# Reordering the steps of a software-pipelined attention stage on TensorE, ScalarE and VectorE

**Profiler page.** One profiled execution on the slowest core, in us unless ns is written; L12 is line 12 of the kernel. 1 busy time (PEld: TensorE's weight loads), 2 busy tenths in 40 slices (PEclk: granted clock), 3 DMA queues, 4 the chain that ended last, 5 costly groups with the idle time before them and its releaser, 6 DMA issues. The chain is left out here.

```text
span 1651.1 us, 31760 instructions
## 1 busy us (share of the span) xinstructions
PE 1315.2 (80%) x10558; PEld 1072.3 (65%) x10559; DVE 1194.1 (72%) x2042; ACT 829.5 (50%) x1240; POOL 488.4 (30%) x483
## 2 busy tenths in 40 slices
PE   6189999999998629999268999999998499960087
PEld 3178888888897318998247777788887344320066
DVE  3979755566555569965278888888888677999854
ACT  4456433333332316633145555555555466887664
POOL 0236755555543033553121322222224000000000
PEclk9589999999999759999667888888888589985599
DMA  9567422322222656732510000000000100453211
GB/s 326 180 200 230 74 47 50 52 45 48 49 45 27 205 179 184 206 50 29 141 50 10 11 10 10 10 10 10 10 10 1 39 1 0 166 201 142 102 46 58
DMA packets 104262, 134.71 MB, mean 82 GB/s; under 512 B 16625, under 2 KB 88305, under 8 KB 102385
## 3 DMA queue, kind: packets, MB, share of 16 engines
q1 hardware_dynamic: 82672, 103.73, 19.0%
q0 software_dynamic: 21504, 29.83, 10.6%
HBM read 88.43 MB, written 45.11 MB: 81 GB/s over the span
## 5 line engine op out<-in xcount | busy, mean ns | idle before, releaser
L627 ACT ACTIVATE top_x_all<-top_h_ps,top_b1T 128x256 f32<-128x256 f32 x448 | 185.4, 474 | 308.2 <-PE top_h_ps L503 300.6
L501 PE MATMUL top_h_ps<-top_xT_hi,top_w_hi 128*128 128x256 f16 x896 | 245.7, 274 | 0.0
L502 PE MATMUL top_h_ps<-top_xT_lo,top_w_hi 128*128 128x256 f16 x896 | 245.6, 274 | 0.0
L503 PE MATMUL top_h_ps<-top_xT_hi,top_w_lo 128*128 128x256 f16 x896 | 245.6, 274 | 0.0
L519 PE MATMUL top_y_ps<-top_w_hi,top_x_all 128*128 x896 | 244.2, 273 | 0.0
L520 PE MATMUL top_y_ps<-top_w_lo,top_x_all 128*128 x896 | 244.2, 273 | 0.0
L521 PE MATMUL top_y_ps<-top_w_hi,top_x_all 128*128 x896 | 244.2, 273 | 0.0
L816 DVE CAST top_x_all<-top_x_all 128x512 f16<-128x512 f32 x224 | 98.1, 438 | 146.6 <-ACT top_x_all L627 146.6
L818 DVE TENSOR_TENSOR top_x_all<-top_x_all 128x512 f16<-128x512 f32 x224 | 155.6, 694 | 7.7
L355 POOL DMA_INDIRECT x_sum<-top_x_all,top_row_of_slot x56 | 94.5, 1688 | 175.3 <-DVE top_x_all L830 157.5
L1632 PE MATMUL ffn_ps<-ffn_dT_hi,ffn_yT 128*128 128x256 f16 x192 | 53.5, 278 | 107.2 <-DVE ffn_yT L1916 107.2
(11 more groups left out here) (297 smaller groups left out, 3195.7 us busy)
## 6 DMA issues: line engine op xcount, KB each, us to landing
top_staged<-in_L_xattn_W SPq DMA_DIRECT2D x32, 512.0 KB
top_staged<-in_L_ffn_w SPq DMA_DIRECT2D x32, 512.0 KB
up_raw<-ffn_u_all SPq DMA_DIRECT2D x48, 256.0 KB, 2.0
ffn_yT<-up_raw SPq DMA_DIRECT2D x12, 1024.0 KB, 4.8
top_w_lo<-in_ctx SPq DMA_DIRECT2D x4, 1024.0 KB, 9.6
top_x_all<-in_x SPq DMA_DIRECT2D x4, 1024.0 KB, 11.9
x_sum<-top_x_all SPq DMA_DIRECT2D x4, 1024.0 KB, 11.8
normed<-top_w_lo SPq DMA_DIRECT2D x4, 1024.0 KB, 4.6
```

Source lines behind the costliest of these rows:

```text
L501: nc.tensor.matmul(out, hi, xT_hi[p][:, c, :], start=(c == 0), stop=False)
L502: nc.tensor.matmul(out, hi, xT_lo[p][:, c, :], start=False, stop=False)
L503: last = nc.tensor.matmul(out, lo, xT_hi[p][:, c, :], start=False, stop=(c == DC - 1))
L627: last = nc.scalar.activation(h32[:, fc * R:(fc + 1) * R], h_ps[:, b, q * R:(q + 1) * R], ACT.Relu, bias=b1T[:, bass.ds(e * FC + fc, 1)], ...
```

**Old kernel.**

| | before |
|---|---|
| time, median of 3 runs | 1650.94 us (1649.87 to 1651.84) |
| profiled execution | 1652.78 us, span 1651.1 us |
| busy over the span | PE 1315.2 us (80%), DVE 1194.1 us (72%), ACT 829.5 us (50%), POOL 488.4 us (30%) |
| attention, first score product to last | 841.4 us to 1277.5 us |
| within 900 to 1000 us | PE 91.16, DVE 84.61, ACT 57.99, POOL 27.60 us busy; granted TensorE clock 0.88 |
| within 1100 to 1200 us | PE 91.66, DVE 85.33, ACT 56.90, POOL 30.14 us busy; granted TensorE clock 0.86 |

**Computes.**

```python
Q, K, V = proj(q, wq_w, wq_b), proj(k, wk_w, wk_b), proj(v, wv_w, wv_b)   # q: layernorm(x), k and v: context
scores = jnp.einsum('bhqd,bhkd->bhqk', Q, K) / jnp.sqrt(jnp.float32(D_K))
scores = jnp.where(mask == 0, jnp.float32(1e-09), scores)
attn = jax.nn.softmax(scores, axis=-1)
out = jnp.einsum('bhqk,bhkd->bhqd', attn, V)
out = out.transpose(0, 2, 1, 3).reshape(B, S, H * D_K)
return out @ wo_w.T + wo_b
```

**Modification.** On TensorE, `front_products` is cut in two (`front_products`: query product, `front_pairs`: key and value product), and `front_transposes` in two (`query_transposes`, `key_transposes`). The query transposes come ahead of the output product; the input transposes for the batch two ahead come ahead of the key transposes; the value products of the second half end the slot. On ScalarE, `front_high` is cut into `query_high` and `key_high`, and the copy of the transposed inputs works two batches ahead instead of one. On VectorE, `front_bias` is cut into `query_bias` and `key_bias`, the mask is a step of its own, the shift of each half follows its maximum directly, the low part of the inputs is made two batches ahead, and the normalised input three ahead. No instruction is added or dropped in a batch.

```diff
@@ -1092,6 +1092,8 @@
                     mm = nc.tensor.matmul(out, a_lo, wT_hi[:, 0, c, :], start=False, stop=(c == DC - 1))
                 mm.then_inc(s_q[p], 1)
 
+            def front_pairs(m, p, i):
+
                 last(pe, s_kT, m, p)
                 for c in range(DC):
                     a_hi, a_lo = inT_hi[:, 2 + c, :], inT_lo[:, 2 + c, :]
@@ -1100,12 +1102,14 @@
                     mm = nc.tensor.matmul(front[1][:], a_lo, kvT_hi[:, c, :], start=False, stop=(c == DC - 1))
                 mm.then_inc(s_kv[p], 1)
 
-            def front_transposes(m, p, i):
+            def query_transposes(m, p, i):
                 this(pe, s_ql, m, p)
                 for c in range(HC):
                     mm = nc.tensor.transpose(front[0][:].bitcast(F16)[:, c * P:(c + 1) * P],
                                              q_parts[:, 2 * c:2 * c + 2].rearrange("p h k d -> p (h k d)"), ident16[:])
                 mm.then_inc(s_qt[p], 1)
+
+            def key_transposes(m, p, i):
                 this(pe, s_kl, m, p)
                 this(pe, s_v32, m, p)
                 for c in range(HC):
@@ -1161,16 +1165,18 @@
 
             def slot(on):
                 on(scores, 0, 0)
+                on(front_products, 1)
                 on(prob_transposes, -1, 1)
+                on(front_pairs, 1)
                 on(out_transposes, -2)
-                on(front_products, 1)
                 on(value_products, -1, 0)
                 on(scores, 0, 1)
+                on(query_transposes, 1)
+                on(out_product, -2)
                 on(prob_transposes, 0, 0)
-                on(out_product, -2)
-                on(front_transposes, 1)
+                on(front_in, 2)
+                on(key_transposes, 1)
                 on(value_products, -1, 1)
-                on(front_in, 2)
 
             slots(pe, slot)
 
@@ -1197,10 +1203,12 @@
                 this(act, s_tp, m, p)
                 A.activation(inT_hi[:].rearrange("p c t -> p (c t)"), front[0][:], ACT.Copy).then_inc(s_th[p], 1)
 
-            def front_high(m, p, i):
+            def query_high(m, p, i):
                 this(act, s_q32, m, p)
                 q2 = q32[:].rearrange("p (h d) -> p h d", h=H).unsqueeze(2).to_broadcast([P, H, 2, DK])
                 A.activation(q_parts[:, :, 0:2, :], q2, ACT.Copy).then_inc(s_qh[p], 1)
+
+            def key_high(m, p, i):
                 this(act, s_k32, m, p)
                 k2 = k32[:].rearrange("p (h d) -> p h d", h=H).unsqueeze(2).to_broadcast([P, H, 2, DK])
                 A.activation(k_parts[:, :, 0:4:2, :], k2, ACT.Copy).then_inc(s_kh[p], 1)
@@ -1227,13 +1235,14 @@
                 A.activation(oT_hi[:].rearrange("p c t -> p (c t)"), oT_ps[:, 0:D], ACT.Copy).then_inc(s_oh[p], 1)
 
             def slot(on):
-                on(front_in, 1)
                 on(prob_copy, -1, 1)
+                on(query_high, 1)
                 on(out_high, -2)
-                on(front_high, 1)
                 on(exps, 0, 0)
+                on(key_high, 1)
+                on(query_copy, 1)
                 on(prob_copy, 0, 0)
-                on(query_copy, 1)
+                on(front_in, 2)
                 on(key_copy, 1)
                 on(exps, 0, 1)
 
@@ -1310,13 +1319,16 @@
                 V.tensor_tensor(inT_lo[:].rearrange("p c t -> p (c t)"), front[0][:],
                                 inT_hi[:].rearrange("p c t -> p (c t)"), ALU.subtract).then_inc(s_tl[p], 1)
 
-            def front_bias(m, p, i):
+            def query_bias(m, p, i):
                 this(dve, s_q, m, p)
 
-                last(dve, s_kl, m, p)
                 last(dve, s_ql, m, p)
                 V.scalar_tensor_tensor(q32[:], front[0][:, 0:D], 1 / QS, biases[:, 0, :], ALU.mult, ALU.add).then_inc(s_q32[p], 1)
+
+            def key_bias(m, p, i):
                 this(dve, s_kv, m, p)
+
+                last(dve, s_kl, m, p)
                 V.scalar_tensor_tensor(k32[:], front[1][:, 0:D], 1 / WEIGHT_SCALE, biases[:, 1, :], ALU.mult, ALU.add).then_inc(s_k32[p], 1)
 
             def value_bias(m, p, i):
@@ -1332,11 +1344,13 @@
 
             wide = [P, HC, P]
 
-            def softmax_top(m, p, i, r):
+            def softmax_mask(m, p, i, r):
                 this(dve, s_s[r], m, p)
                 dve.sem_inc(s_go)
                 V.copy_predicated(S[:, r], masked[:].unsqueeze(1).to_broadcast(wide),
                                   tiny[:].unsqueeze(1).to_broadcast(wide)).then_inc(s_mask[r][p], 1)
+
+            def softmax_top(m, p, i, r):
                 this(dve, s_mask[r], m, p)
                 V.tensor_reduce(top[:, r * HC:(r + 1) * HC], S[:, r], AX_X, ALU.max).then_inc(s_top[r][p], 1)
 
@@ -1371,16 +1385,19 @@
                 V.scalar_tensor_tensor(row, oT_ps[:, D:2 * D], 1 / WEIGHT_SCALE, row, ALU.mult, ALU.add).then_inc(s_done[p], 1)
 
             def slot(on):
-                on(front_low, 1)
-                on(normalise, 2)
+                on(softmax_mask, 0, 0)
+                on(query_bias, 1)
                 on(softmax_top, 0, 0)
-                on(front_bias, 1)
                 on(softmax_shift, 0, 0)
                 on(out_low, -2)
+                on(key_bias, 1)
+                on(softmax_mask, 0, 1)
                 on(value_bias, 1)
                 on(softmax_top, 0, 1)
+                on(softmax_shift, 0, 1)
+                on(front_low, 2)
+                on(normalise, 3)
                 on(finish, -2)
-                on(softmax_shift, 0, 1)
                 on(divide, -1)
                 on(row_statistics, -3)
 
```

**Outcome.** The kernel now needs 4.5% less time.

The changed kernel takes 1576.47 us, median of 4 runs (1574.65 to 1579.33), against 1651.39 us for the kernel before. The ratio is 0.9548, with a 95% interval of 0.9531 to 0.9565: 75 us less.

A forecast was written before the change was run, and what follows sets the result against it. TensorE was taken to bound the 13.64 us slot, and VectorE the changed one at 11.0 to 11.9 us. Taking 11.6 us, 2.0 us less over some 28 slots, saves 57 us: 1594 us, range 1577 to 1626.

The forecast's parts named there:

- what VectorE needs for a slot: Attention slot: VectorE's own work is about 11.9 us, from its waits of 1.20 and 0.57 us a slot.
- the wait costs a slot 1.13 us: TensorE's wait for the exponentials: 1.13 us idle, 0.85 us on slowed transposes, an estimated 0.9 us on work behind them.
- the two groups behind them: TensorE's output product and query transposes behind the waiting transposes, slowed by the same ratio, an estimated 0.9 us.
- TensorE needs 10.8 us a slot: TensorE in an attention slot, without the wait and the slow running behind it: about 10.8 us.
- VectorE then becomes the bound: Changed attention slot: no work added, VectorE's waits shrink, and VectorE sets the slot at 11.0 to 11.9 us.
- some of TensorE's slack comes back: Part of TensorE's slack returns as short waits with some slow stretches; slot taken as 11.6 us, 2.0 us less.
- its two largest waits: VectorE's waits per slot in the kernel before: 1.20 us for the value products, 0.57 us for the output product.
- the slow second mask: VectorE's second mask takes 2.06 us instead of 1.23, apparently beside GpSimd; part of that overlap goes with the change.
- some 28 slots gain: Attention: some 28 steady slots of 32 each save 2.0 us, 57 us in all.
- The way to the other side: Input transposes need the same slot's query copy, ScalarE gets tight, TensorE waits twice; 0.3 us more a slot, 1660 us.

**Why the prediction was wrong.**

The prediction gave 1594 us, 1577 to 1626; 1576.47 us was measured, half a us below that range. The direction was right, and so was the way of the gain: TensorE's wait and the slow clock behind it. The gain was put too small, as one term of it was mis-sized: what VectorE needs for a slot.

The main cause of the measured gain is that TensorE no longer waits in a slot of the attention (one batch), and so no longer loses its clock: it was busy for 91.4 us of 100 at a granted clock of 0.88, and is busy for 99.8 at 1.00. Before, a loop set the slot: the value products of a batch, VectorE's steps from the division to the first shift, the first exponentials, the transposes behind them, and then, still inside the loop, the output product and the query and key transposes, 13.64 us in all. In it TensorE waited 1.13 us for the exponentials. With this wait filled by 18 useless products, and no order changed, the kernel took 1611.81 us, 12.19 us a slot, at a granted clock of 1.00: 40 us of the gain is clock. The other 35 us (12.19 to 10.82 us a slot) is for the most part the wait itself, which only the new orders take away, at the same clock. The two sides of the reordering count together: TensorE's order alone gave 1626.35 us, the changed kernel with the first half's transposes back in front 1617.47 us, and both 1576.47 us.

Point by point:

- That the wait costs a slot 1.13 us, 0.85 us on the transposes and an estimated 0.9 us on the two groups behind them, 2.9 us in all: right as a whole. The slot fell by 2.82 us. The slow clock's share, put at 1.75 us, came out at 1.45 us with the wait filled.
- That TensorE needs 10.8 us a slot without wait and slow clock: right. The slot is 10.82 us, with TensorE busy for 99.8% of it.
- That VectorE then becomes the bound at 11.0 to 11.9 us, and that some of TensorE's slack comes back as waits with slow stretches, so 11.6 us: wrong, and this is the step that failed. VectorE is busy for 97.6% of 10.82 us, 10.56 us a slot, less than TensorE's 10.8, and what it still waits for is TensorE's score products, so there was no slack to come back. Its own work was put too high in three places. It was taken as the slot less its two largest waits, 11.9 us, while the busy time was 11.7 us (85.75 us in 100, times 13.64); a third wait, 0.16 us a slot for ScalarE's copy of the transposed inputs, was left in. For the 11.6 us only part of the slow second mask was taken off (the 11.0 has all of it off), and all of it went (2.06 us to 1.23), as in the changed order the mask starts before GpSimd's work on the keys and isn't held up. That leaves 10.9 us, and the last 0.3 us was in no term: where one VectorE instruction follows another without a wait, their times overlap by about 0.08 us in the trace, and the three waits that are gone make three such places more, an estimated 0.24 us.
- That some 28 slots gain: about right. 28 times 2.82 is 79 us, and 76.2 us was saved in the attention. Some is lost at its ends: the first score products start 2.5 us later, and in the last slots one mask takes 4.59 us beside an operation of GpSimd on the next stage's weights, where the longest before took 2.37.
- The way to the other side, that the input transposes wait for the query copy and ScalarE's row gets tight: it didn't happen, but the margin is small. With the first half's transposes back in front of the query transposes, the input transposes waited 0.55 us for that copy, and the kernel lost 41 of the 75 us.

The slow second mask cost nothing in the old order: with most of GpSimd's work beside it left out, the kernel took 1651.62 us, ratio 1.0003. In the new order it is another matter, and no run settles it. VectorE's 10.56 us with the 0.83 us of the slow mask would be an estimated 11.4 us, more than the slot has, so that the mask is fast again may be needed for the 10.82 us. Three more sums on GpSimd in the changed kernel were meant to slow it, but held up the key's low part and TensorE instead (1618.5 us).

**What to carry to other kernels.**

When engines hand work round in a loop, follow it from one wait to the next until the sum equals the period, and move out of it what needs nothing of it; work inside the loop costs its full time, and a slow operation outside it costs nothing until its engine is the one that is full. Price a TensorE wait with the slow stretch behind it: here 1.13 us of idle time cost 1.45 us more, and filling it with useless products already brought 40 of the 75 us. When the bound is about to change engine, take the next engine's need from its busy time in that stage, not from the period less its largest waits, and ask for each slowed operation whether it will still be slowed in the new order.

**What the runs showed of the hardware.**

- Short waits can be enough for the slow clock, but not each time. With waits of up to 0.3 us for the exponentials and 0.55 us for the query copy in a slot, the same transposes took 1.09 us in two slots and 1.84 in the third; with a wait of 0.57 us a slot on average for the key's low part the mean granted clock was 0.90. The kernels with such waits also spread more: 1608.3 to 1623.66 us, against 1609.93 to 1612.62 with the wait filled.
- VectorE's predicated copy (the mask) and GpSimd's operations hold each other up, and the one that starts first is served. The copy took 2.06 us behind an operation of GpSimd and 1.23 us when it began first, and then GpSimd's operation took 1.52 us instead of 1.15. The Trainium skill, page "SBUF — State Buffer", section "SBUF: two separate sides", calls this an exclusive lock on a shared port pair, which a VectorE operation with two SBUF inputs contends for with a GpSimd operation that reads SBUF, and which the first to start holds for its whole length; the copy's mask and fill value are two such inputs. These traces agree on who is served first. They don't show that the copy is held to the other's end: behind a GpSimd operation recorded from 1192.04 us for 5.41 us, the copy of 1192.64 us took 4.59 and ended 0.2 us before it, though it needs 1.2 us by itself (ends on GpSimd are rough in the trace). A maximum over values in PSUM and the shift into SBUF were not slowed beside GpSimd (1.22 and 1.2 us). The two rows of the changed kernel:

```profile
1192.04 5.41 POOL L1053 TENSOR_SCALAR ffn_act_all<-ffn_act_all 128x1536 f32<-128x1536 f32 x1
...
1192.64 4.59 DVE L1350 COPY_PREDICATED attn_S<-attn_masked,attn_tiny 128x1024 f32<-128x1024 int32 x1
```
